# Attention scores: queries and keys in two float32r parts on half the rows, in place of three bf16 parts

## What was changed

Queries and keys are split in two parts of type float32r (a float32 in memory, rounded when it is written as float32r) in place of three bf16 parts. The stack of one product has 48 rows (50 with the two rows of the maximum) in place of 96 (98), and it is loaded twice, at rows 0 and 64. Successive score and maxima products use the lower and the upper copy in turn. The order of the two products of a maxima pair, and their place between the score products, move so that halves alternate. The third part and the bf16 identity are gone, and the store of a chunk moves one step ahead.

```diff
-PARTS = 3
-STACK = 6 * HD
+PARTS = 2
+STACK = 3 * HD
 SHIFT = 2
+TILE = 64
 FULL = STACK + SHIFT
...
             def load_head(h, b):
...
-                at_row = 0
-                for n in (3, 2, 1):
-                    sp.dma_start(q_slot[b][at_row:at_row + n * HD, :], rows(0, 0, n)).then_inc(head_ld[b], 16)
-                    at_row += n * HD
-                at_row = 0
-                for p in (0, 0, 0, 1, 1, 2):
-                    sp.dma_start(k_slot[b][at_row:at_row + HD, :], rows(1, p, p + 1)).then_inc(head_ld[b], 16)
-                    at_row += HD
+                for half in (0, TILE):
+                    sp.dma_start(q_slot[b][half:half + HD, :], rows(0, 0, 1)).then_inc(head_ld[b], 16)
+                    sp.dma_start(q_slot[b][half + HD:half + STACK, :], rows(0, 0, 2)).then_inc(head_ld[b], 16)
+                    sp.dma_start(k_slot[b][half:half + 2 * HD, :], rows(1, 0, 2)).then_inc(head_ld[b], 16)
+                    sp.dma_start(k_slot[b][half + 2 * HD:half + STACK, :], rows(1, 0, 1)).then_inc(head_ld[b], 16)
...
-            def third_part(i, j):
-                c, b, q = at(i, j)
-                pool.wait_ge(part[1], c + 1)
-                nc.gpsimd.tensor_tensor(split[:, 2, :, :], rest[:, :, :, :].rearrange("p a f n -> p (a f) n"),
-                                        split[:, 1, :, :], ALU.subtract).then_inc(part[2], 1)
-
...
-            def first_rest(i, j):
-                c, b, q = at(i, j)
-                pool.wait_ge(part[0], c + 1)
-                nc.gpsimd.tensor_tensor(rest[:, :, :, :].rearrange("p a f n -> p (a f) n"),
-                                        rot[:, :, :, :].rearrange("p a f n -> p (a f) n"),
-                                        split[:, 0, :, :], ALU.subtract).then_inc(rest_s, 1)
+            def low_halves(i, j):
+                c, b, q = at(i, j)
+                pool.wait_ge(high_s, c + 1)
+                whole = rot[:, :, :, :].rearrange("p a f n -> p (a f) n")
+                nc.gpsimd.tensor_tensor(whole.bitcast(F32R), whole, high[:, :, :], ALU.subtract).then_inc(low_s, 1)
...
-            def second_part(i, j):
-                c, b, q = at(i, j)
-                act.wait_ge(rest_s, c + 1)
-                nc.scalar.activation(split[:, 1, :, :], rest[:, :, :, :].rearrange("p a f n -> p (a f) n"),
-                                     ACT.Copy).then_inc(part[1], 1)
...
-            def max_unit(n, b, u):
-
-
-                qb, kc = u // QC, u % QC
...
-                last = nc.tensor.matmul(m_ps[:, kc % 2 if early else kc, :], q_slot[b][0:STACK, qb * P:(qb + 1) * P],
-                                        k_slot[b][0:STACK, kc * 512:(kc + 1) * 512], start=True, stop=True)
-                if u % 2:
-                    last.then_inc(mps, 1)
+            def max_unit(n, b, u):
+
+                early = known(n[0], 0) and u // 2 < EARLY_PAIRS
+                qb, kc = u // QC, u % QC
+                rows = slice(TILE * (kc % 2), TILE * (kc % 2) + STACK)
+                return nc.tensor.matmul(m_ps[:, kc % 2 if early else kc, :],
+                                        q_slot[b][rows, qb * P:(qb + 1) * P].bitcast(F32R),
+                                        k_slot[b][rows, kc * 512:(kc + 1) * 512].bitcast(F32R), start=True, stop=True)
+
+            def max_pair(n, b, u, lower_first=True):
+
+                max_pair_free(n, b, u)
+                max_unit(n, b, u if lower_first else u + 1)
+                max_unit(n, b, u + 1 if lower_first else u).then_inc(mps, 1)
...
             def score_unit(n, b, s, j):
...
-                nc.tensor.matmul(score_bank(n, s, j), k_slot[b][0:FULL, s * P:(s + 1) * P],
-                                 q_slot[b][0:FULL, j * 512:(j + 1) * 512], start=True, stop=True).then_inc(sps, 1)
+                rows = slice(TILE * (j % 2), TILE * (j % 2) + FULL)
+                nc.tensor.matmul(score_bank(n, s, j), k_slot[b][rows, s * P:(s + 1) * P].bitcast(F32R),
+                                 q_slot[b][rows, j * 512:(j + 1) * 512].bitcast(F32R), start=True, stop=True).then_inc(sps, 1)
...
                     units = max_units(n, s)
                     for ahead, u in units[:1]:
-                        max_unit(landed(n + ahead, h + (b + ahead) // BATCH), (b + ahead) % BATCH, u)
+                        max_pair(landed(n + ahead, h + (b + ahead) // BATCH), (b + ahead) % BATCH, u, lower_first=False)
                     score_unit(n, b, s, 3)
-                    for ahead, u in units[1:]:
-                        max_unit(landed(n + ahead, h + (b + ahead) // BATCH), (b + ahead) % BATCH, u)
+                    for ahead, u in units[2:3]:
+                        max_pair(landed(n + ahead, h + (b + ahead) // BATCH), (b + ahead) % BATCH, u)
```

More of the change, by code:

```diff
@@ L20 @@
 F32 = mybir.dt.float32
-BF16 = mybir.dt.bfloat16
+F32R = mybir.dt.float32r
 ALU = mybir.AluOpType
@@ L85, in macaron @@
     out_tiles = out.rearrange("b n d -> (b n) d").rearrange("(t p) d -> p t d", p=P)
-    qk_scr = nc.dram_tensor("qk_scr", [BATCH, 2, PARTS, 2, P, SEQ], BF16, kind="Internal").ap()
+    qk_scr = nc.dram_tensor("qk_scr", [BATCH, 2, PARTS, 2, P, SEQ], F32, kind="Internal").ap()
     v_scr = nc.dram_tensor("v_scr", [TOKENS, DIM], F32, kind="Internal").ap()
@@ L107, in macaron @@
         idf = sb("idf", [P, P])
-        idb = sb("idb", [P, P], BF16)
         minus_half = sb("minus_half", [P, CT])
@@ L130, in macaron @@
         vsl = sb("vsl", [P, BATCH, KB, VCOLS])
-        ones = sb("ones", [P // 2, SHIFT * SEQ // (P // 2)], BF16)
+        ones = sb("ones", [P // 2, SHIFT * SEQ // (P // 2)])
         mx = sb("mx", [P, 2, KB, 2])
         negmax = sb("negmax", [P, KB])
-        shift = sb("shift", [P, SHIFT, KB], BF16)
-        shiftT = sb("shiftT", [SHIFT * KB, P], BF16)
-        q_slot, k_slot = [sb("q_slot0", [P, SEQ], BF16)], [sb("k_slot0", [P, SEQ], BF16)]
+        shift = sb("shift", [P, SHIFT, KB])
+        shiftT = sb("shiftT", [SHIFT * KB, P])
+        q_slot, k_slot = [sb("q_slot0", [P, SEQ])], [sb("k_slot0", [P, SEQ])]
         early = ExitStack()
@@ L146, in macaron @@
         rot = sb("rot", [P, 2, 2, CHUNK], F32, early)
-        rest = prod
-        split = sb("split", [P, PARTS, 4, CHUNK], BF16, early)
+        high = sb("high", [P, 4, CHUNK], F32, early)
         vout = sb("vout", [P, CT, DIM], F32, early)
@@ L153, in macaron @@
         for b in range(1, BATCH):
-            q_slot.append(sb(f"q_slot{b}", [P, SEQ], BF16))
-            k_slot.append(sb(f"k_slot{b}", [P, SEQ], BF16))
+            q_slot.append(sb(f"q_slot{b}", [P, SEQ]))
+            k_slot.append(sb(f"k_slot{b}", [P, SEQ]))
         oT = sb("oT", [P, HD, VCOLS])
@@ L165, in macaron @@
         m_ps, s_ps, o_ps = ps[:, 0:4, :], ps[:, 4:6, :], ps[:, 6, :]
-        c_ps = ps[:, 7, 0:P // 2].bitcast(BF16)
+        c_ps = ps[:, 7, 0:P]
         aT_ps = ps[:, 7, 0:DIM].rearrange("p (k t) -> p k t", k=KO)
@@ L199, in macaron @@
         const = sem("const")
-        ident_s = sem("ident_s")
         bn_a, stats_a, veps_a, rstd_a, xn_a = (sem(n) for n in ("bn_a", "stats_a", "veps_a", "rstd_a", "xn_a"))
@@ L211, in macaron @@
         rot_s = sem("rot_s")
-        part = [sem(f"part{n}") for n in range(PARTS)]
-        rest_s = sem("rest_s")
-        rest2_s = sem("rest2_s")
+        high_s, low_s = sem("high_s"), sem("low_s")
         qk_st, v_st = sem("qk_st"), sem("v_st")
-        QK_ST, V_ST = 4 * 16, 16
-        LOADS = 10
+        QK_ST, V_ST = 2 * PARTS * 16, 16
+        LOADS = 9
+        ONES_LD, SHIFT_LD = 2 * 16, 2 * 16
         head_ld = [sem(f"head_ld{b}") for b in range(BATCH)]
@@ L320, in store_qk @@
                 c, b, q = at(i, j)
[L321 to L324, removed]
+                sp.wait_ge(high_s, c + 1)
+                sp.wait_ge(low_s, c + 1)
+                for a in range(2):
+                    for part, of in ((0, high[:, 2 * a:2 * a + 2, :]), (1, rot[:, a, :, :])):
+                        sp.dma_start(qk_scr[b, a, part, :, :, q * CHUNK:(q + 1) * CHUNK].rearrange("r p n -> p r n"),
+                                     of).then_inc(qk_st, 16)
             def load_head(h, b):
@@ L343, in store_shift @@
                 sp.wait_ge(shiftT_s, n + 1)
-                for r in range(SHIFT):
-                    sp.dma_start(q_slot[b][STACK + r:STACK + r + 1, :],
-                                 shiftT[KB * r:KB * r + KB, :]).then_inc(shift_ld, 16)
+                for half in (0, TILE):
+                    sp.dma_start(q_slot[b][half + STACK:half + FULL, :], shiftT[:, :]).then_inc(shift_ld, 16)
             def first_load(b):
@@ L353, in first_load @@
                 if b:
-                    sp.wait_ge(ones_ld, 16 * b)
-                sp.dma_start(k_slot[b][STACK:FULL, :], ones[:, :]).then_inc(ones_ld, 16)
+                    sp.wait_ge(ones_ld, ONES_LD * b)
+                for half in (0, TILE):
+                    sp.dma_start(k_slot[b][half + STACK:half + FULL, :], ones[:, :]).then_inc(ones_ld, 16)
```

(72 more changed lines are left out.)

## The program it belongs to

```python
# x: (4, 2048, 256) float32; 16 heads of 16 columns
x = x + 0.5 * ffn(layernorm(x), W_r, W_k, W_v, mu_r, mu_k)
x = x + attn(layernorm(x), qkv_w, qkv_b, proj_w, proj_b)
x = x + 0.5 * ffn(layernorm(x), W_r, W_k, W_v, mu_r, mu_k)

def attn(x, ...):
    q, k, v = split(x @ qkv_w.T + qkv_b)       # 16 heads of 16
    q = q * cos + rotate_half(q) * sin         # k likewise
    a = softmax(einsum("abhqd,abhkd->abhqk", q, k) * 16 ** -0.5)
    out = einsum("abhqk,bhkd->abhqd", a, v)
    return merge_heads(out) @ proj_w.T + proj_b
```

## Where the time went without the edit

| | us |
|---|---|
| median of 3 runs | 3883.56 (3883.43 to 3883.62) |
| profiled execution, its span | 3875.7 |
| TensorE busy | 3670.7 (95%) |
| VectorE busy | 3122.6 (81%) |
| ScalarE busy | 2521.1 (65%) |
| GpSimd busy | 351.3 (9%) |
| score products (L1010), 4096 | 1436.7, mean 386 ns |
| maxima products (L891), 4096 | 1240.1, mean 384 ns |
| value products (L1019), 8192 instructions | 1113.3, mean 610 ns |
| maxima on VectorE (L676), 2048 | 2412.6, mean 1219 ns |
| exponentials (L582), 4096 | 2222.5, mean 595 ns |

### Its profile

How to read it: one execution, slowest core, us unless ns; L and a number is a source line. 1 busy time by engine, 2 the same in 40 slices (tenths; PEclk the granted TensorE clock), 3 DMA queues, 4 the chain that set the end, 5 groups by cost and what they waited for, 6 DMA issues and landing times.

```text
span 3875.7 us, 63411 instructions
## 1 busy us (share of the span) xinstructions
PE 3670.7 (95%) x19008; PEld 1343.9 (35%) x19008; DVE 3122.6 (81%) x3617; ACT 2521.1 (65%) x4610; POOL 351.3 (9%) x265
## 2 busy tenths in 40 slices
PE   7777769999999999999999999999999999999999
PEld 4544432323232323232323232323232323233277
DVE  7888888878787888787878787878787878788477
ACT  3333326777777777777777777777777777777733
POOL 3555543000000000000000000000000000000000
PEclk9888879999999999999999999999999999999999
DMA  4111211000000000000000000000000000000011
GB/s 160 66 65 65 69 62 42 20 21 20 21 20 21 20 21 20 21 20 21 20 21 20 21 20 21 20 21 20 21 20 21 20 21 20 21 20 11 1 38 49
DMA packets 203820, 118.67 MB, mean 31 GB/s; under 512 B 140088, under 2 KB 190520, under 8 KB 203192
## 3 DMA queue, kind: packets, MB, share of 16 engines
q1 hardware_dynamic: 202344, 113.18, 10.1%
q10 hardware_dynamic: 1104, 0.85, 0.1%
HBM read 71.50 MB, written 41.94 MB: 29 GB/s over the span
## 4 chain that ended last, share of the span: by engine, by line
PE 89%; DVE 6%; issue 4%; POOL 1%; ACT 0%; DVEq 0%; ACTq 0%; POOLq 0%
PE ps L1010 27%; PE ps L1019 27%; PE ps L891 22%; PE ps L865 5%; PE ps L948 3%; PE ps L915 2%; PE ps L1033 1%; DVE xres L666 1%; DVE mx L676 1%; PE ps L858 1%; DVE xn L627 1%; DVE gate L663 1%; DVE bn L615 1%; DVE vout L717 0%; POOL rstd L411 0%
## 5 line engine op out<-in xcount | busy, mean ns | idle before, releaser
L676 DVE TENSOR_REDUCE mx<-ps 128x1 f32<-128x1024 f32 x2048 | 2412.6, 1219 | 527.7 <-PE ps L891 527.4
L582 ACT ACTIVATE probs<-ps 128x512 f32<-128x512 f32 x4096 | 2222.5, 595 | 822.4 <-PE ps L1010 819.2
L1010 PE MATMUL ps<-q_slot,k_slot 98*128 98x512 bf16 x4096 | 1436.7, 386 | 44.6 <-issue 43.7
L891 PE MATMUL ps<-k_slot,q_slot 96*128 96x512 bf16 x4096 | 1240.1, 384 | 24.2 <-DVE mx L676 19.2
L1019 PE MATMUL ps<-probs,vsl 128*32 128x512 f32 x8192 | 1113.3, 610 | 0.0
L1010 PEld LDWEIGHTS ps<-q_slot,k_slot 98*128 98x128 bf16 x4096 | 389.3, 97 | 1449.5 <-ACT probs L582 1154.8
L891 PEld LDWEIGHTS ps<-k_slot,q_slot 96*128 96x128 bf16 x4096 | 398.8, 98 | 423.3 <-DVE mx L676 46.5
L409 POOL TENSOR_TENSOR veps<-mv,eps 128x4 f32<-128x4 f32 x48 | 9.7, 201 | 3316.9 <-DVE mv L620 3316.9
L1019 PEld LDWEIGHTS ps<-probs,vsl 128*32 128x32 f32 x8192 | 166.3, 108 | 285.8 <-issue 275.8
L858 PE MATMUL ps<-idf,xn 128*128 128x128 f32 x384 | 64.4, 323 | 117.4 <-DVE xn L627 117.4
L627 DVE TENSOR_SCALAR xn<-xres,mv,rstd 128x256 f32 (+1 forms) x192 | 123.5, 705 | 24.8 <-POOL rstd L411 24.8
(11 more groups left out here) (59 smaller groups left out, 1546.2 us busy)
## 6 DMA issues: line engine op xcount, KB each, us to landing
qk_scr<-split SPq DMA_DIRECT2D x64, 384.0 KB, 3.5
k_slot<-qk_scr SPq DMA_DIRECT2D x384, 64.0 KB
q_slot<-qk_scr SPq DMA_DIRECT2D x64, 192.0 KB
v_scr<-vout SPq DMA_DIRECT2D x16, 512.0 KB, 2.9
q_slot<-qk_scr SPq DMA_DIRECT2D x64, 128.0 KB
vsl<-v_scr SPq DMA_DIRECT2D x64, 128.0 KB
out<-xres SPq DMA_DIRECT2D x16, 512.0 KB, 2.9
xres<-x SPq DMA_DIRECT2D x3, 2048.0 KB, 8.2
```

The costliest lines, as they stand in the source:

```text
L582: nc.scalar.activation(probs[:, s % 2, j, :], score_bank(n, s, j), ACT.Exp, scale=SCALE).then_inc(exps, 1)
L676: nc.vector.tensor_reduce(mx[:, b % 2, pair // 2, pair % 2:pair % 2 + 1], m_ps[:, k:k + 2, :].rearrange("p a n -> p (a n)"), AX.X, ALU.max ...
L891: last = nc.tensor.matmul(m_ps[:, kc % 2 if early else kc, :], q_slot[b][0:STACK, qb * P:(qb + 1) * P], k_slot[b][0:STACK, kc * 512:(kc + ...
L1010: nc.tensor.matmul(score_bank(n, s, j), k_slot[b][0:FULL, s * P:(s + 1) * P], q_slot[b][0:FULL, j * 512:(j + 1) * 512], start=True, stop=T ...
```

## Expected

It took attention steps to be bound by a 2.89 us loop between engines, as long as TensorE's chain. 3884 - 65 (hidden work) + 50 (weight loads) - 7 (first stage) = 3862; predicted 3865 us, range 3790 to 3990.

## Measured

The edit cost 4.4% of the run time.

The kernel became slower: 4052.93 us (4047.19 to 4062.64, 4 runs) against 3883.49 us (3882.03 to 3883.62, 4 runs) for the kernel before, ratio 1.0442 (95% interval 1.0427 to 1.0457). The profiled execution spans 4053.9 us, where that of before spanned 3875.7 us.

What follows compares the result with a forecast made beforehand.

Steps and rivals of the forecast that it cites:

- the loop, and what overlap would bring: Attention step: a 2.89 us loop between engines stays; overlap only hides projection and transposes of attn, about 65 us.
- to stream as fast as a bf16 one: Attention score and maxima products: assumed that a float32r product streams in 0.22 us; no row showed its cost.
- the size of the weight load: Two places of the attention loop: float32 weights load 0.04 us slower at each, 80 us at worst, about half if hidden.
- the loads and the turns between tilings: Rival, attention loop: both add 0.1 us at two places, giving 4020 us; slower as a whole had chance 0.42.
- the first stage: Before attention: a ScalarE cast and a GpSimd subtraction fewer per chunk, neither its bound, 5 to 10 us at its end.
- the larger DMA bytes: Loads and stores: DMA bytes grow with the engines 8% busy; no time was put in the sum.

## Review

### Why the prediction was wrong

The prediction was 3865 us, 18 us below before, with a range of 3790 to 3990. The kernel took 4053 us.

**The main cause.** A float32r score product loads its weights in 0.183 us and a bf16 one in 0.092, and two such products stand in the loop that sets the length of every attention step: the end of the fourth exponential, the second score product, the value products, the third score product, two exponentials, and round again. That loop went from 2.88 to 3.09 us, 1024 times. With only the type put back to bf16, in two parts on the same alternating halves, the step was 2.87 us, a head 46.29 us in place of 49.82, and the kernel took 3768.5 us, 2.9% less than before. Of the 287 us between the profiles of these two changed kernels, 60 heads at the median are 212 us, the time up to the first transposes of attn is 45, and the time that goes behind the turns of the program's loop over heads is 24. That it is this loop and not TensorE's throughput was shown by issuing one product of each step of the float32r kernel twice: a score product inside the loop cost 0.23 us a step (4325 us in all), a maxima product outside it a hundredth of a us (4083 us), though TensorE was then busy for 95% of the span.

**Right: the loop, and what overlap would bring.** The prediction said that the overlap of opposite halves would not shorten the step, and would only hide the projection and the transposes of attn, 1.0 us per head. With two bf16 parts on alternating halves a head took 46.29 us where the kernel before takes 47.35, so 1.06 less. It also took a float32r product to stream as fast as a bf16 one, 0.22 us: that holds, as a product issued twice inside the loop cost 0.23 us more, at full clock. The Trainium skill (FP8 and Floating Point Precision, TensorE Precision Notes) has four passes for true float32 and a reduced precision beside it. The traces agree: the projection's two float32 products of 256 columns took 0.86 us in the kernel before, four times what their columns take in bf16, and float32r pays no such price.

**Wrong: the size of the weight load.** This is the step that failed. The prediction took 0.04 us more per load, from the transposes' float32 load of 0.141 us, which made 80 us at worst; it expected about half of that, as partly hidden, and put 50 in the sum. The row was the wrong one: the loads of the projection, float32 matmuls that are no transposes, already took 0.188 us in the trace of the kernel before (min/median/max in ns):

```profile
L1033 PEld LDWEIGHTS ps<-w_p,attnT x256: 187/188/193, 658.5 to 3693.8; 128*128 128x128 f32 x128
```

And nothing was hidden. The way from the fourth exponential to the value products grew by 0.11 us, the way from the third score product to the next exponential by 0.12; the loads are 0.09 of each, and what the other 0.02 or 0.03 is, no run tells. Per head, 49.82 - 46.29 = 3.53 us lost to the type, less the 1.06 gained by the halves, is 2.47 us net, 148 us over 60 heads, where the prediction had a net gain of 15. The Trainium skill (TensorE: Matmul & The Clock Gate, Weight-path perf modes — Fast Weight Load (FWL) and DoubleRow) has a fast weight load for 128 weights whose type is not FP32; here 0.092 us in bf16 against 0.183 in float32r agrees, if float32r counts as FP32 there. The prediction named as a rival that the loads and the turns between tilings (from products on 64 rows to products on all 128 and back) add 0.1 us at both places, for 4020 us. That size was nearly right, and the projection's 0.188 us spoke for it. The turns between tilings had no visible part in it: with bf16 on the same halves the two ways took 0.32 us from the load on and 0.43 us, as in the kernel before (0.32 and 0.42). That 4020 lies within 1% of 4053 is in part luck, as it holds neither the clock nor the first stage below.

**Missing: the clock.** The prediction had no term for the granted clock, which was 0.99 in the attention stage before. The program's loop over heads turns once in four heads, and TensorE then waits some 3 us for instructions, before and after alike. Behind such a turn TensorE now runs at half clock (1.2 GHz) for 3 to 34 us where it did for 3 to 7 us, and those intervals came to 35 us more in all. With bf16 parts on the same halves the time at half clock is 154 us against 48 before and 215 after, and the intervals came to 12 us more. Why the clock returns later was not settled.

**Wrong: the first stage.** The prediction said that the third part's GpSimd subtraction bound nothing, for 5 to 10 us at the stage's end. Twelve chunks took 392.9 us before and 356.5 after, 3.0 us less each. VectorE's normalisations in them (`xn`, 97 instructions in either kernel) took 77.6 us before and 34.1 after. The timeline of the kernel before shows how:

```profile
294.49 4.06 POOL L416 TENSOR_TENSOR split<-prod,split 128x2048 bf16<-128x2048 f32 x1
294.66 5.00 DVE L627 TENSOR_SCALAR xn<-xres,mv,rstd 128x256 f32 x4 [1.50 <-POOL rstd L411]
```

Four normalisations that take 0.41 us each at the median needed 5.00 us while the subtraction ran, the longest alone 4.04. In the kernel after:

```profile
280.21 1.38 DVE L603 TENSOR_SCALAR xn<-xres,mv,rstd 128x256 f32 x4
```

That GpSimd's operation held VectorE up is argued from these rows; no run took the subtraction out alone. The Trainium skill (SBUF — State Buffer, SBUF: two separate sides) calls the port pair that GpSimd shares with some operations of VectorE an exclusive lock, held for the whole instruction, which agrees with one instruction of 4.04 us beside one of 4.06. The kernel gave most of the gain back at once, by a term that the prediction put at nothing, the larger DMA bytes: with float32 slots TensorE waited twice for the loads of the first heads, 31.9 us in all, where with bf16 slots it waited 4.8 us. So the first transposes of attn came only 10.9 us earlier than before; with bf16 parts they came 56 us earlier. The waits of TensorE from 422 to 600 us in the kernel after (us in total, times, longest):

```profile
PE ps L870 <- DMA vsl<-v_scr: 31.9, 2, 20.8
```

### What to carry to other kernels

When an engine is nearly full, look for a loop between engines that is just as long before counting what the engine will gain: the products in the loop count at their full latency, weight load and all, and the others hardly at all. A cost that is hidden in a stream of products is paid in full where the product must wait for another engine, so price a change of type by the weight load of the matmul nearest to it in type and shape, not by that of a transpose. And look in the trace for single instructions many times longer than their median: they can show two engines in each other's way where the busy shares show nothing.

### What was not expected of the hardware

- With every score and maxima product on rows 0 to 49, TensorE stayed at half clock for 5966 us, though it was busy for 99.8% of the 100 us from 1000 us on, and the kernel took 6697 us (one run); the kernel before, on 96 and 98 rows, and the kernel after, with the halves in turn, ran the same count of products at full clock for most of the stage. What decides it no run here separates.
- A float32r weight load of 50 x 128 takes 0.183 us, a bf16 one 0.092 us; the streams of 512 columns take nearly the same, 0.23 and 0.22 us.
- Two products in opposite halves started within 0.01 us of each other, in bf16 and in float32r.
